# Grouped attention in a fused four-layer kernel: another order of the first jobs and of the last reciprocals

## What was changed

The second query job ("q", 1) gets another bank, and its high and low parts are taken inside the loop: by ScalarE behind the exponentials of half 0, by VectorE behind the maxima of half 1. The value product ("v", 0) moves to step 1 and to the bank `C0`; VectorE adds its bias to it behind the copy of turned half 0. At the end the turn of the last reciprocals stands ahead of the last value product and goes to the other bank of `psC`, and the parts of the output are reordered.

```diff
@@ -761,7 +761,7 @@
     S2 = psS[:, 2]
     T0, T1, T2, C0, C1 = psT[:, 0], psT[:, 1], psT[:, 2], psC[:, 0], psC[:, 1]
     JOBS = [("k", 0, T0, "dve", -1), ("q", 0, T1, "dve", -1), ("ks", 0, C0, "act", -1), ("ks", 1, T2, "dve", -1),
-            ("qs", 0, C1, "act", -1), ("qs", 1, S2, "dve", -1), ("q", 1, T1, "dve", -1), ("v", 0, T0, "dve", -1),
+            ("qs", 0, C1, "act", -1), ("qs", 1, S2, "dve", -1), ("q", 1, C1, "dve", -1), ("v", 0, C0, "dve", 1),
             ("ks", 2, C1, "act", 1), ("qs", 2, C1, "dve", 3), ("ks", 3, C1, "act", 5), ("qs", 3, C1, "dve", 7)]
     HIGH = [job for job in JOBS if job[0] in "kq"]
 
@@ -786,6 +786,10 @@
     def copies(m):
 
         return copied[copier(m)], len([x for x in range(m + 1) if copier(x) == copier(m)])
+
+    def rec_bank(u):
+
+        return (u + 1) % 2 if u == BLOCKS - 1 else u % 2
 
     def own(j):
 
@@ -892,13 +896,15 @@
 
         def turn_rec(u):
             pe.wait_ge(rec_ready, u + 1)
-            nc.tensor.transpose(psC[:, u % 2, P:2 * P], rec[:, :], ident).then_inc(rec_turned, 1)
+            if u == BLOCKS - 1:
+                pe.wait_ge(attended, u)
+            nc.tensor.transpose(psC[:, rec_bank(u), P:2 * P], rec[:, :], ident).then_inc(rec_turned, 1)
 
         def spread_rec(u):
             if u == 0:
                 wait_loaded(pe, "expand")
             pe.wait_ge(recT_ready, u + 1)
-            nc.tensor.matmul(psC[:, u % 2, 2 * P:3 * P], expand, recT[:, :], start=True, stop=True
+            nc.tensor.matmul(psC[:, rec_bank(u), 2 * P:3 * P], expand, recT[:, :], start=True, stop=True
                              ).then_inc(rec_spread, 1)
 
         def output(t, parts):
@@ -924,8 +930,7 @@
             make(job)
         score(0)
         score(1)
-        for job in jobs_at(-1)[6:]:
-            make(job)
+        make(named("q", 1))
         score(2)
         for m in range(HALVES):
             if m + RING < HALVES:
@@ -941,14 +946,12 @@
             if m % (2 * J) == 4 and u >= 0:
                 spread_rec(u)
         context_of(STEPS - 2)
+        turn_rec(BLOCKS - 1)
         output(0, ["addend", 0])
+        spread_rec(BLOCKS - 1)
         context_of(STEPS - 1)
-        turn_rec(BLOCKS - 1)
-        output(1, ["addend"])
-        spread_rec(BLOCKS - 1)
-        output(1, [0])
         output(0, [1])
-        output(1, [1])
+        output(1, ["addend", 0, 1])
 
     def scalar(act):
         def take(job):
@@ -986,13 +989,13 @@
 
         def copy_recT(u):
             act.wait_ge(rec_turned, u + 1)
-            nc.scalar.copy(recT[:, :], psC[:, u % 2, P:2 * P]).then_inc(recT_ready, 1)
+            nc.scalar.copy(recT[:, :], psC[:, rec_bank(u), P:2 * P]).then_inc(recT_ready, 1)
 
         def copy_R(u):
             act.wait_ge(rec_spread, u + 1)
             if u >= 1:
                 act.wait_ge(attended, u)
-            nc.scalar.copy(R[:, :], psC[:, u % 2, 2 * P:3 * P]).then_inc(R_ready, 1)
+            nc.scalar.copy(R[:, :], psC[:, rec_bank(u), 2 * P:3 * P]).then_inc(R_ready, 1)
 
         load_act(act)
 
@@ -1022,11 +1025,14 @@
         ins.then_inc(prepared, 1)
         act.wait_ge(prepared, 4)
         for job in jobs_at(-1):
-            take(job)
+            if job != named("q", 1):
+                take(job)
         context.scalar(act)
         for m in range(HALVES + 2):
             if m < HALVES:
                 exponentials(m)
+            if m == 0:
+                take(named("q", 1))
             if m >= 2 and copier(m - 2) == "act":
                 copy_turned(m - 2)
             for job in jobs_at(m - 1)[:max(m, 0)]:
@@ -1114,15 +1120,15 @@
 
         wait_loaded(dve, "k")
         for job in jobs_at(-1):
-            if job[0] != "v":
+            if job != named("q", 1):
                 take(job)
         wait_loaded(dve, "mask")
         for m in range(HALVES + 2):
             if m < HALVES:
                 top(m)
             u = m // (2 * J) - 1
-            if m == 0:
-                take(named("v", 0))
+            if m == 1:
+                take(named("q", 1))
             if m >= 2 and copier(m - 2) == "dve":
                 copy_turned(m - 2)
             for job in jobs_at(m - 1)[:max(m, 0)]:
```

## What the kernel has to compute

```python
q = hidden_state @ Wq + bq
k = encoder_hidden_state @ Wk + bk
v = encoder_hidden_state @ Wv + bv
...
scores = jnp.einsum('bkgld,bksd->bkgls', q, k) * scale
scores = scores + encoder_attention_mask[:, :, None, :, :]
attn = jax.nn.softmax(scores, axis=-1)
out = jnp.einsum('bkgls,bksd->bkgld', attn, v)
out = out.transpose(0, 3, 1, 2, 4).reshape(b, l, H)
out = out @ Wo + bo
x = out + hidden_state
mu = jnp.mean(x, axis=-1, keepdims=True)
var = jnp.var(x, axis=-1, keepdims=True)
return (x - mu) * jax.lax.rsqrt(var + EPS) * gamma + beta
```

## Where the time went without the edit

| what | value |
|---|---|
| median of 3 runs | 306.84 us (306.69 to 307.69) |
| the profiled execution's own time | 306.91 us |
| its span, slowest core | 305.1 us (the cores: 304.0 to 305.1) |
| busy in the span | PE 286.2 us, DVE 209.3, ACT 201.8, POOL 154.7 |
| granted TensorE clock | 0.999 to 1.000 on all cores |
| grouped attention, loop and output | from about 14 to 62 us of the span |
| mask transfer | issued at 8.67 us, 4.9 us to landing |
| `first_rows` transfer (bias rows) | issued at 9.10 us, 7.0 us to landing |

### Its profile

One profiled execution on the slowest core, in us unless ns is written; L12 is line 12 of the kernel. 1 busy time (PEld: TensorE's weight loads), 2 busy tenths in 40 slices (PEclk: granted clock), 3 DMA queues, 4 the chain that ended last, 5 costly groups with the idle time before them and its releaser, 6 DMA issues.

```text
span 305.1 us, 6715 instructions; the slowest of 8 cores (304.0 to 305.1 us)
## 1 busy us (share of the span) xinstructions
PE 286.2 (94%) x2356; PEld 256.2 (84%) x2356; DVE 209.3 (69%) x569; ACT 201.8 (66%) x541; POOL 154.7 (51%) x204
## 2 busy tenths in 40 slices
PE   7789999898799999999999999999999999998996
PEld 7567777687699999999888999999997887766585
DVE  0389999578877878877578778778756013688340
ACT  8489999557675666766386856766757335587652
POOL 8183990546869777788617678776392000000000
PEclk9999999999999999999999999999999999999999
DMA  5599556251678579786953687531034300000000
GB/s 147 126 290 321 200 206 197 84 166 43 208 218 265 209 200 311 228 208 210 280 201 52 227 218 272 179 99 34 3 139 118 159 0 0 2 0 2 2 0 18
DMA packets 10514, 44.55 MB, mean 146 GB/s; under 512 B 1137, under 2 KB 2161, under 8 KB 9202
## 3 DMA queue, kind: packets, MB, share of 16 engines
q1 hardware_dynamic: 7890, 29.98, 31.6%
q0 software_dynamic: 2448, 13.63, 14.7%
q10 hardware_dynamic: 144, 0.52, 0.6%
HBM read 44.00 MB, written 0.13 MB: 145 GB/s over the span
## 4 chain that ended last, share of the span: by engine, by line
PE 56%; POOL 15%; issue 9%; DVE 9%; ACT 7%; DMA 2%; SPq 0%; DVEq 0%; POOLq 0%; ACTq 0%
PE banks L1591 8%; PE banks L1707 5%; POOL wide_qkv L1364 5%; PE banks L1688 4%; PE banks L1650 4%; PE banks L1663 4%; POOL wide_qkv_last L1364 4%; PE banks L1260 4%; ACT gqa_Sm L977 4%; PE banks L1268 3%; PE banks L868 3%; DMA first_a<-in_first_a 2%; POOL wide_wo L1347 2%; PE banks L1674 2%; PE banks L560 2%
## 5 line engine op out<-in xcount | busy, mean ns | idle before, releaser
L1797 ACT ACTIVATE banks<-banks,wide_nmax 128x257 f32<-128x257 f32 x64 | 28.4, 444 | 41.1 <-DVE wide_nmax L1888 41.1
L1364 POOL TENSOR_TENSOR wide_qkv<-wide_qkv_full,wide_qkv 128x768 fp32r<-128x768 f32 x22 | 40.0, 1839 | 0.2
L1535 POOL TENSOR_TENSOR shared<-wide_v_full,shared 128x512 fp32r<-128x512 f32 x16 | 20.6, 1287 | 28.4 <-ACT shared L1790 28.4
L977 ACT ACTIVATE gqa_Sm<-gqa_Sm,gqa_nmax 128x256 f32<-128x256 f32 x64 | 31.9, 502 | 1.5 <-DVE gqa_nmax L1091 1.3
L1663 PE MATMUL banks<-shared 128*128 128x258 f32 x192 | 29.6, 286 | 2.7 <-DVE wide_Pr L1898 1.8
L1688 PE MATMUL banks<-shared 128*128 128x256 f32 x192 | 30.2, 293 | 0.0
L1898 DVE TENSOR_SCALAR wide_Pr<-banks,wide_rec 128x256 f32<-128x256 f32 x64 | 28.0, 480 | 1.1
L1663 PEld LDWEIGHTS banks<-shared 128*128 128x128 f32 x192 | 25.4, 189 | 4.0 <-DVE wide_Pr L1898 1.8
L1707 PE MATMUL banks<-wide_wo,wide_ctxT 128*128 128x256 f32 x192 | 25.9, 282 | 0.8 <-DVE wide_ctxT L1909 0.8
L1888 DVE TENSOR_REDUCE wide_nmax<-banks 128x1 f32<-128x257 f32 x64 | 24.5, 419 | 2.9 <-PE banks L1663 2.8
L1707 PEld LDWEIGHTS banks<-wide_wo,wide_ctxT 128*128 128x128 f32 x192 | 23.8, 188 | 1.9 <-DVE wide_ctxT L1909 1.2
(11 more groups left out here) (249 smaller groups left out, 756.5 us busy)
## 6 DMA issues: line engine op xcount, KB each, us to landing
wide_qkv_full<-in_qkv SPq DMA_DIRECT2D x16, 768.0 KB, 5.3
wide_qkv<-in_qkv POOLq DMA_DIRECT2D x11, 768.0 KB, 6.2
wide_wo_full<-in_wo SPq DMA_DIRECT2D x16, 256.0 KB, 4.2
wide_qkv_last<-in_qkv POOLq DMA_DIRECT2D x5, 768.0 KB, 5.1
value_rows<-in_bv SPq DMA_DIRECT2D x2, 1024.0 KB, 13.3
learned_value_rows<-in_bias_v SPq DMA_DIRECT2D x2, 1024.0 KB, 15.7
mlp_w<-in_w_fc SPq DMA_DIRECT2D x2, 1024.0 KB, 8.2
mlp_w<-in_mlp_w SPq DMA_DIRECT2D x2, 1024.0 KB, 7.9
```

The costliest lines, as they stand in the source:

```text
L977: nc.scalar.activation(Sm[:, m % SM, at], Sm[:, m % SM, at], ACT.Exp, bias=nmax[:, m % SM, x:x + 1], scale=-1.0, accum_out=sums[:, m // (2 ...
L1364: pool.tensor_tensor(self.qkv[g % self.QKV_RING][:, 1, piece], self.qkv_full[:, g % 2, piece], self.qkv[g % self.QKV_RING][:, 0, piece].bi ...
L1797: nc.scalar.activation(psS[:, n % RING, 0:self.KS], psS[:, n % RING, 0:self.KS], ACT.Exp, bias=self.nmax[:, n % 4:n % 4 + 1], accum_out=se ...
```

## Timing with the edit

Run time went down by 0.71%.

The changed kernel takes 304.71 us (304.52 to 304.99), the kernel before on the same chip 306.81 us. The ratio is 0.9929, 95% interval 0.9917 to 0.9941: 0.6 to 0.8% faster, about 2.1 us. Two of the later executions (334.58 us of the kernel before, 334.45 us of one variant) had several cores at a granted clock of 0.83 to 0.92, and the ratios leave them out.

A forecast was written before the change was run, and what follows sets the result against it. The prediction took VectorE and ScalarE as full in the grouped attention's loop (7.89 and 7.99 of 8 us), so only an earlier start and removed idle time pay: 1.4 + 0.4 = 1.8 us, giving 305.0 us, range 304.2 to 306.1.

The forecast's parts named there:

- this term: Start of the grouped attention's loop: of VectorE's 2.03 us idle ahead of the first maxima, about 1.4 us is won.
- The last waits at the end: End of grouped attention: TensorE's 0.32 and 0.29 us waits lie under other work; gives 0.4 us, as queue gaps stay.
- GpSimd's chain: Next stage: GpSimd, idle 3.17 us until this layer's normed rows arrive, starts earlier by as much, so the gain carries.
- The rival: In the loop, bias adds and low part delay a half's copy and TensorE's queue: 307.9 us; slower by over 0.3%: 0.04.

The follow-up runs named there:

- the first group: The kernel before, unchanged, run again beside the first of two groups of experiments; median 307.11 us.

## Afterwards

### Why the prediction was right, and where it was off

The prediction was 305.0 us (304.2 to 306.1); measured were 304.71 us, ratio 0.9929 (0.9917 to 0.9941).

**The main cause: idle time of VectorE ahead of the first maxima.** Before, VectorE's program put the low part of the second queries ahead of the first maxima. On core 2 VectorE was free at 14.31 us. The mask had landed at 13.6 us and the first scores (L856) ended at 14.24, but VectorE stood idle 2.03 us for a part that none of the first halves needs:

```profile
13.76 0.48 PE L856 MATMUL banks<-gqa_Kst,shared 128*128 128x256 f32 x2 [0.76 <-ACT gqa_Qst L967]
```
```profile
16.34 0.48 DVE L1060 SCALAR_TENSOR_TENSOR gqa_qparts<-banks,gqa_bq_scaled,gqa_qparts 128x256 fp32r<-128x256 f32 x1 [2.03 <-ACT gqa_qparts L959]
16.74 0.41 DVE L1091 CUSTOM_DVE_ANT_0 gqa_Sm<-banks,mask 128x256 f32<-128x256 f32 x1
...
56.94 0.25 DVE L1106 RECIPROCAL gqa_rec<-gqa_sums 128x16 f32<-128x16 f32 x1 [0.33 <-ACT gqa_Sm L977]
```

In the changed kernel this wait is 0.49 us long, on every core. Core 6, from VectorE's copy of spread queries (`gqa_Qst`) just ahead of the first maxima to the last reciprocals:

```profile
12.96 0.67 DVE L1079 COPY gqa_Qst<-banks 128x512 f32<-128x512 f32 x1
...
54.71 0.25 DVE L1112 RECIPROCAL gqa_rec<-gqa_sums 128x16 f32<-128x16 f32 x1 [0.33 <-ACT gqa_Sm L980]
```

The difference of the wait, 1.54 us, is what the whole loop ends earlier by: counted from the start of that copy, the last reciprocals come after 41.75 us instead of 43.30 (medians of the cores). On these two cores VectorE executes the same 167 instructions in this stretch and is busy for 40.46 us before and 40.47 after, and its other waits of 0.2 us and more are the same three (0.21, 0.20 and 0.33 us). With only this start changed, and the old end, the kernel took 305.34 us against 307.11 (0.9942, 0.9924 to 0.9961). The Trainium skill, "PSUM — Partial Sum Buffer", section "Engine vs sequencer instructions", calls the queues of ScalarE, VectorE and GpSimd "strict FIFO". The trace agrees: VectorE stood idle 2.03 us although the maxima behind the wait were ready.

**The size of this term.** The prediction had 1.4 us, from an estimated 0.6 us of idle time left; 0.49 were left and 1.55 us came. It rightly counted VectorE's idle time and not the 2.35 us by which the first maxima start earlier. The other 0.8 us show in the lead of the maxima, that is how much earlier than before those of a half start. The low part (0.40 us from its start to the next one's) and the idle time that is left (0.49) now lie between half 1 and half 2, and there the lead falls by 0.98 us, from 3.13 to 2.15. Two short pauses of VectorE ahead of later copies shrink (from 0.11 us to none and from 0.17 to 0.09), which gives 0.19 back by half 9. The bias adds stand in the loop in both kernels, before behind half 0 and now behind half 2. Shifting the low part one half further back, which left 0.22 us idle instead of 0.49, brought the end of the loop 0.18 us forward: VectorE's time is what counts there.

**The last waits at the end.** Predicted were 0.4 us from two waits of TensorE, 0.32 us for the turned reciprocals and 0.29 us for the last attended block. Measured were 0.34: the stretch from the last reciprocals to the second norm statistics went from 5.54 to 5.20 us, and with the new end alone the kernel took 306.09 us against 306.46 (0.9984, 0.9973 to 0.9995). The statistics on core 2 before and on core 6 after:

```profile
62.48 0.43 DVE L1147 BATCH_NORM_STATS2 gqa_stats<-banks 128x6 f32<-128x256 f32 x1 [0.15 <-PE banks L915]
```
```profile
59.90 0.43 DVE L1153 BATCH_NORM_STATS2 gqa_stats<-banks 128x6 f32<-128x256 f32 x1 [0.86 <-PE banks L921]
```

Both waits were read from rows of weight loads (PEld), which overlap the matmuls. By their records, whose ends are modelled, matmuls were still running through the whole of both waits (60.18 to 60.50 and 61.45 to 61.74 us on core 2), so by these records the two waits were not lost in full. In the new order the last turn goes into another bank than the value product still to come, so ScalarE can read it while TensorE writes that product. The Trainium skill, "PSUM — Partial Sum Buffer", section "PSUM bank collisions raise a hardware error", says that TensorE writing and another engine reading one bank in the same quadrant at once is an error, not a wait. No run here shows that.

**Behind the grouped attention.** The prediction said that GpSimd's chain starts earlier by as much as the normed rows do. That step held on five cores of eight only. On the other three GpSimd's first weight sum waits for a transfer of weights (before, on one core); on core 4, and for comparison on core 6:

```profile
68.42 3.62 POOL L1370 TENSOR_TENSOR wide_qkv_last<-wide_qkv_full,wide_qkv_last 128x768 fp32r<-128x768 f32 x2 [3.44 <-DMA wide_qkv_last<-in_qkv]
```
```profile
67.88 3.62 POOL L1370 TENSOR_TENSOR wide_qkv_last<-wide_qkv_full,wide_qkv_last 128x768 fp32r<-128x768 f32 x2 [3.19 <-DVE shared L153]
```

From the second norm statistics (59.85 and 59.90 us) that is 8.57 us on core 4 and 7.98 on core 6. The delay cost nothing at the end: the last of GpSimd's sums into this tile (`wide_qkv_last`) comes 68.64 us after these statistics on core 4 and 68.63 on core 6, and the end of the wide stages 168.39 and 168.35 us after them (before: 168.37, the median). So the gain reached the end in full, with some slack in GpSimd's chain that the prediction had not seen.

**The rival and the bank.** The prediction's strongest way to a slower kernel (307.9 us) had the bias adds and the low part delay a copy in the stretch where VectorE has no slack, and each round trip lose more. It did not happen: the lead of the maxima falls twice, by 0.98 us with the low part and then from 2.15 us at half 2 to 1.36 at half 3, as the adds take their 0.8 us. It falls no further, and is steady at 1.55 us from half 9 on. The new bank of the value product is worth little by itself. With the queries' parts moved and the value product in its old bank and place the loop ended 0.15 us later than in the changed kernel, and the kernel took 305.40 us against 307.11 of the one before (0.9943). With the new bank alone, the product made where it was and the queries' parts in their old place, it ended 0.13 us later than in the kernel before.

**What stays open.** How much each of the two waits at the end gave of the 0.34 us was not measured apart. Where the 0.09 us went by which the loop gained less than VectorE's idle time fell, when the low part was shifted one half further back, is not known either.

### What to carry to other kernels

What follows was seen in one loop, bound by VectorE. Ahead of a loop in which an engine has no slack, look for waits of that engine for something the first rounds do not need, and put that piece behind the first rounds' work. What is won is the idle time that vanishes, less what is newly waited for, and not the amount by which the first round starts earlier. A product of TensorE that fills the time in which TensorE would wait for another engine should be moved only if TensorE keeps something to do there.

### What the runs showed that was not expected

Behind a wait of 1.53 us TensorE lost its clock on six of eight cores. With the value product moved into the loop and the queries' parts left ahead of the maxima, TensorE had 1.01 us of work between 14 and 16 us and 1.09 between 16 and 18 on core 2. The granted clock was 0.85 in the latter stretch and then 0.50 (1.2 of 2.4 GHz) to 24 us, and the loop, counted from VectorE's copy ahead of the first maxima to the last reciprocals, took 46.33 us there instead of 43.30. The kernel as a whole took 308.46 us against 307.11 (1.0043, 1.0029 to 1.0057). Whether it happens differs from core to core: two, with the same idle time, had no fall and took 43.89 and 43.97 us. With the product put back into that wait (0.64 us of idle time left) all cores kept their clock, in ten executions, and took 43.43 us. The Trainium skill, "TensorE: Matmul & The Clock Gate", section "What's actually happening", says that a hardware monitor sets the array's clock by how busy it has been recently. The trace agrees, with the fall behind a stretch that was about half busy.

The kernel before has short falls too, now and then. Beside the experiments it ran 33 times at 306.1 to 307.8 us, and in 10 of these executions one or two cores have a mean clock of 0.994, with a span 0.4 to 1.5 us longer than the median of the eight. In 18 executions of kernels in which the queries' parts stand behind the first maxima (the changed kernel and three variants), no core is under 0.998. No kept trace shows where such a fall lies in the kernel before, so its cause is not shown. It raises the median of the kernel before, 307.11 us in the first group: with only the start changed the whole times differ by 1.77 us, and the loop by 1.55.
